# Inserted projections in an attention loop: another order of VectorE's copies, keys staged in SBUF, sums opened ahead of the loop

**Trace summary.** The page is one execution under the profiler, slowest core; times in us unless marked ns, Lnnn a source line. Parts: engine busy times, 40 slices in busy tenths (PEclk is TensorE's granted clock), DMA queues, the critical chain, the costliest instruction groups (busy, mean ns, idle before and its releaser), DMA issues.

```text
span 124.0 us, 3136 instructions; the slowest of 8 cores (120.8 to 124.0 us)
## 1 busy us (share of the span) xinstructions
PE 103.8 (84%) x1241; PEld 58.4 (47%) x1241; DVE 67.3 (54%) x305; ACT 73.8 (59%) x91; POOL 21.8 (18%) x31
## 2 busy tenths in 40 slices
PE   5799859987980999999999999999989996867960
PEld 1255338634530555564555545555545553414750
DVE  5779866987078418655464561222650207786540
ACT  4014624219990428889789799788799997001300
POOL 8423910043103400350000340000000000031000
PEclk9999995589998559999999999999999999999599
DMA  3788301657000034067070070070700000000001
GB/s 78 91 148 252 125 0 36 151 157 170 3 0 0 5 60 114 5 145 214 5 160 15 0 169 5 8 161 5 150 25 0 0 5 0 8 0 0 0 18 33
DMA packets 7620, 7.82 MB, mean 63 GB/s; under 512 B 1060, under 2 KB 6836, under 8 KB 7604
## 3 DMA queue, kind: packets, MB, share of 16 engines
q1 hardware_dynamic: 7172, 7.27, 25.2%
q10 hardware_dynamic: 432, 0.33, 1.4%
HBM read 2.73 MB, written 0.13 MB: 23 GB/s over the span
## 4 chain that ended last, share of the span: by engine, by line
PE 43%; ACT 22%; DVE 20%; DMA 6%; issue 4%; POOL 1%; ACTq 0%; DVEq 0%; SPq 0%
ACT probs L423 21%; PE ps L548 11%; PE ps L564 10%; PE ps L483 5%; PE ps L489 4%; DMA wmod_sb<-wmod_dram 4%; PE ps L648 4%; PE ps L476 2%; DMA K_op<-k_parts 2%; DVE k_parts L788 2%; DVE k_parts L780 2%; PE ps L442 2%; DVE junk L957 1%; DVE sp_tm L764 1%; DVE h_tm L714 1%
## 5 line engine op out<-in xcount | busy, mean ns | idle before, releaser
L423 ACT ACTIVATE probs<-ps 128x1024 f32<-128x1024 f32 x64 | 62.1, 1022 | 15.3 <-PE ps L548 14.9
L564 PE MATMUL ps<-probs,V_op 128*32 128x256 f32 x512 | 35.1, 393 | 1.2 <-ACT probs L423 0.4
L548 PE MATMUL ps<-Q_op,K_op 32*128 32x256 f32 x512 | 24.8, 310 | 7.3 <-DVE vT L775 3.7
L548 PEld LDWEIGHTS ps<-Q_op,K_op 32*128 32x128 f32 x512 | 18.6, 191 | 21.4 <-issue 20.8
L564 PEld LDWEIGHTS ps<-probs,V_op 128*32 128x32 f32 x512 | 13.5, 110 | 13.7 <-ACT probs L423 4.0
L442 PE MATMUL ps<-ones_bf 128*128 128x512 bf16 x61 | 17.4, 426 | 2.9 <-DVE ones_bf L685 1.5
L442 PEld LDWEIGHTS ps<-ones_bf 128*128 128x128 bf16 x61 | 6.1, 107 | 10.8 <-issue 2.9
L328 POOL TENSOR_TENSOR small<-small,half 128x2 f32<-128x2 f32 (+1 forms) x6 | 4.8, 804 | 27.1 <-DVE small L731 27.1
L328 POOL TENSOR_TENSOR pair_root<-pair_in,half 128x4 f32<-128x4 f32 (+1 forms) x6 | 7.3, 1224 | 10.3 <-DVE pair_in L746 10.3
L794 DVE COPY V_op<-ps 128x256 f32<-128x256 f32 x8 | 3.4, 421 | 8.8 <-PE ps L489 8.8
L775 DVE COPY vT<-ps 128x256 f32<-128x256 f32 x8 | 3.4, 422 | 7.3 <-PE ps L476 7.2
(11 more groups left out here) (137 smaller groups left out, 103.8 us busy)
## 6 DMA issues: line engine op xcount, KB each, us to landing
K_op<-k_parts SPq DMA_DIRECT2D x32, 128.0 KB, 2.7
x_tm<-x_dram SPq DMA_DIRECT2D x3, 256.0 KB, 5.6
Q_op<-q_parts SPq DMA_DIRECT2D x5, 64.0 KB, 2.1
x_tm<-x_dram SPq DMA_DIRECT2D x2, 128.0 KB, 3.5
wmod_sb<-wmod_dram SPq DMA_DIRECT2D x1, 256.0 KB, 6.0
w_att_sb<-w_att_dram SPq DMA_DIRECT2D x1, 192.0 KB, 4.9
Q_op<-q_parts ACTq DMA_DIRECT2D x3, 64.0 KB, 2.3
wg_f<-wgt_dram SPq DMA_DIRECT2D x1, 192.0 KB, 2.9
```

What stands on the lines that cost most here:

```text
L423: act.activation(probs[:, j % PROBS, :], score_slot(j), ACT.Exp).then_inc(S["exped"], 1)
L548: ins = pe.matmul(score_slot(2 * pair + i // 2)[:, i % 2, QT * k:QT * (k + 1)], K_op[rows, b, g, P * (t + k):P * (t + k + 1)], Q_op[rows, ...
L564: ins = pe.matmul(sums(g)[32 * i:32 * (i + 1), :], V_op[:, kt, VW * h:VW * h + 32], probs[:, (2 * pair + i // 2) % PROBS, at:at + QT], sta ...
```

**Old kernel.**

- median of 3 runs: 126.81 us (126.64 to 127.22)
- the profiled execution: 126.65 us; span of its slowest core (5) 124.0 us, of the others 120.8 to 122.0 us
- busy on core 5: PE 103.8 us (84%), ACT 73.8 us (59%), DVE 67.3 us (54%), POOL 21.8 us
- Exp of the loop, L423: 64 instructions, 62.1 us, 1022 ns each; ACT idle ahead of them 15.3 us, of which 14.9 us ended by scores (L548)
- PEclk in 40 slices: `9999995589998559999999999999999999999599`
- chain that ended last, by engine: PE 43%, ACT 22%, DVE 20%, DMA 6%

**Computes.**

```python
h = layernorm(x) * (1 + ca) + sa                  # x [2048, 128]
v = log_map_approx(mu, h)                         # clip, sqrt, arccosh: one factor per token
q, k, vv = v @ Wq.T, v @ Wk.T, v @ Wv.T           # 16 heads of 8
g = dynamic_metric(h)                             # two small tanh layers, own tokens
at = softmax((q * g) @ k.T / sqrt(8))             # 2048 x 2048, per head
a = project_static(project_static(mu) + (at @ vv) @ Wo.T * 0.1)
x = x + ga * a
h = layernorm(x) * (1 + cb) + sb
x = x + gb * ((silu(h @ wg.T) * (h @ wu.T)) @ wd.T)
```

**Modification.** The last block of keys is walked in pairs of head groups, so that its second half (half 7) is first read by pair 26, not 25. Half 4 is inserted one pair later. The logarithms stand at other steps. VectorE's work on halves 2 to 7 is written out in another order: the copy of the transposes of half 2 comes ahead of the statistics of later halves and of the factor of half 3. An inserted key bank is copied to `k_full` (128x256, f32, SBUF), which releases the bank (`k_taken`); the high and low parts are made from `k_full`. The two matmuls that open the sums stand ahead of the last warming matmuls, of which there are 2, not 6; of an earlier group of 12 there are 4. ScalarE copies the gates ahead of two of its loads of Q. The first layer norm of the own tokens reads its scale and shift from PSUM, and ScalarE's copies of those come after `hT`. Behind the loop ScalarE makes the squares of the clipped output, and the second layer norm's statistics are taken of columns 1 to 127 while the root of column 0 is under way, and are combined afterwards.

```diff
 BY_HALVES = [(b, g, t) for b in range(NB - 1) for half in range(2) for g in range(NG) for t in (2 * half, 2 * half + 1)]
-BY_GROUPS = [(NB - 1, g, t) for g in range(NG) for t in range(TPB)]
-ORDER = BY_HALVES + BY_GROUPS
+BY_PAIRS = [(NB - 1, 2 * two + g, 2 * half + t) for two in range(2) for half in range(2) for g in range(2) for t in range(2)]
+ORDER = BY_HALVES + BY_PAIRS
...
 INSERT_AT = {}
-for _n, _pairs in ((2, (4, 5, 6)), (3, (7, 8, 9)), (4, (11, 12, 13)), (5, (15, 16, 17)), (6, (19, 20, 21)), (7, (22, 23, 24))):
+for _n, _pairs in ((2, (4, 5, 6)), (3, (7, 8, 9)), (4, (12, 13, 14)), (5, (15, 16, 17)), (6, (19, 20, 21)), (7, (22, 23, 24))):
     for _what, _pair in enumerate(_pairs):
         INSERT_AT[_pair] = (_what, _n)
-LOG_AT = {7: 2, 10: 3, 20: 4, 36: 6}
+LOG_AT = {5: 2, 8: 3, 22: 4, 37: 6}
...
 STARTS = (0, 1, 2, 3, 4, 6)
-(RSTD_A, RSTD_B, Y0_A, Y0_B, PAIR_A, PAIR_B, RSTD_C, RSTD_D, Y0_C, PAIR_C, Y0_D, PAIR_D,
+(RSTD_A, RSTD_B, Y0_A, Y0_B, PAIR_A, PAIR_B, RSTD_C, Y0_C, RSTD_D, PAIR_C, Y0_D, PAIR_D,
  RSTD_REST, Y0_E, PAIR_E, Y0_F, PAIR_F) = range(1, 18)
...
-        def row_gate():
-            return gate_a.unsqueeze(1).to_broadcast([P, NQ, D])
+        def gate_rest():
+            return gate_a[:, 1:D].unsqueeze(1).to_broadcast([P, NQ, D - 1])
...
             pool.memset(plain(shift_none), 0.0).then_inc(S["none_ready"], 1)
+            first_root(2, 2)
             power(RSTD_D, rstd[:, tiles(3)], vare[:, tiles(3)], mhalf[:, 0:2])
-            for n in (2, 3):
-                first_root(n, 2)
-                pair_of_roots(n, 2)
+            pair_of_roots(2, 2)
+            first_root(3, 2)
+            pair_of_roots(3, 2)
             power(RSTD_REST, rstd[:, 2 * TPB:NT], vare[:, 2 * TPB:NT], mhalf[:, 0:2 * TPB])
...
-            act.wait_ge(S["pe_mod"], 1)
+            act.wait_ge(S["h_ready"], 1)
+            act.wait_ge(S["hT_ps"], 1)
+            act.activation(hT[:, :], bank(0)[:, 0:QT], ACT.Identity, bias=mmu_c).then_inc(S["hT_sb"], 1)
             act.activation(ca1, bank(6)[:, 0:D], ACT.Identity, bias=one_c).then_inc(S["scales_ready"], 1)
             act.activation(sa, bank(6)[:, D:2 * D], ACT.Identity).then_inc(S["scales_ready"], 1)
-
-            act.wait_ge(S["hT_ps"], 1)
-            act.activation(hT[:, :], bank(0)[:, 0:QT], ACT.Identity, bias=mmu_c).then_inc(S["hT_sb"], 1)
             for m in range(MH):
...
             load_q(act, 0, 1)
+            act.wait_ge(S["rest_ps"], 1)
+            act.activation(mod[:, 2 * D:4 * D + 2], bank(7)[:, 0:2 * D + 2], ACT.Identity).then_inc(S["gates_sb"], 1)
             load_q(act, 1, 0)
             load_q(act, 1, 1)
-            act.wait_ge(S["rest_ps"], 1)
-            act.activation(mod[:, 2 * D:4 * D + 2], bank(7)[:, 0:2 * D + 2], ACT.Identity).then_inc(S["gates_sb"], 1)
             k_hi(1, bank(4)[:, 0:QT])
...
                 act.preload_act_table_set("exp_and_others")
+                act.wait_ge(S["sp1_ready"], p + 1)
+                for t in range(NQ):
+                    act.activation(sq1[:, t, 1:D], sp1[:, t, 1:D], ACT.Square, accum_out=tail_small[:, 2, t:t + 1])\
+                        .then_inc(S["squared"], 1)
                 act.wait_ge(S["cb1_ready"], 1)
...
                 .then_inc(S["pe_mod"], 1)
-            keep_warm(12, bank(5))
+            keep_warm(4, bank(5))
             pe.wait_ge(S["fixed_in"], 16)
...
+            def open_sums():
+
+                for i in (6, 7):
+                    pe.matmul(bank(i), zero_bf[:, 0:P], ones_bf[:, :], start=True, stop=False)
+
+            pe.wait_ge(S["zero_ready"], 1)
             pe.wait_ge(S["scales_ready"], 2)
...
             pe.wait_ge(S["qg_ready"], 1)
+            pe.wait_ge(S["vT_dve"], 2)
             values(1, bank(5))
+            pe.wait_ge(S["gates_sb"], 1)
+            open_sums()
             pe.wait_ge(S["shift_ready"], 1)
-            keep_warm(6, bank(2))
+            keep_warm(2, bank(2))
...
                     if what == KEYS:
-                        pe.wait_ge(S["k_low"], n + 1)
+                        pe.wait_ge(S["k_taken"], n - 1)
                     if what == VALUES:
...
-                pe.wait_ge(S["zero_ready"], 1)
-                if p == 0:
-                    pe.wait_ge(S["vT_dve"], 2)
-                    pe.wait_ge(S["gates_sb"], 1)
-                else:
+                if p:
                     pe.wait_ge(S["y_ready"], NQ)
-                for i in (6, 7):
-                    pe.matmul(bank(i), zero_bf[:, 0:P], ones_bf[:, :], start=True, stop=False)
+                    open_sums()
                 for pair in range(STEPS // 2 + 1):
...
                 dve.wait_ge(S["k_ps"], n + 1)
-                dve.tensor_copy(k_parts[:, n % 2, 0, :], bank_of(KEYS, n)).then_inc(S["k_hi"], 1)
-                k_low(n, bank_of(KEYS, n))
+                dve.tensor_copy(k_full[:, :], bank_of(KEYS, n)).then_inc(S["k_taken"], 1)
+                dve.wait_ge(S["k_taken"], n - 1)
+                dve.tensor_copy(k_parts[:, n % 2, 0, :], k_full[:, :]).then_inc(S["k_hi"], 1)
+                k_low(n, k_full[:, :])
...
                 moments(tiles(n))
-            dve.wait_ge(S["scales_ready"], 1)
-            centre(0)
-            centre(1)
+            own = h_tm[:, 0:NQ, :]
+            ca_ps, sa_ps = (bank(6)[:, D * i:D * (i + 1)].unsqueeze(1).to_broadcast([P, NQ, D]) for i in range(2))
             dve.wait_ge(S["pow_out"], RSTD_A)
-            dve.wait_ge(S["scales_ready"], 2)
+            for t in range(NQ):
+                vec.did(dve.tensor_scalar(h_tm[:, t, :], x_tm[:, t, :], mv[:, t, 0:1], rstd[:, t:t + 1], ALU.subtract, ALU.mult))
             vec.after()
-            vec.did(normalise(0))
-            normalise(1).then_inc(S["h_ready"], 1)
+            dve.wait_ge(S["pe_mod"], 1)
+            vec.did(dve.scalar_tensor_tensor(own, ca_ps, 1.0, own, ALU.add, ALU.mult))
             vec.after()
+            dve.tensor_tensor(own, own, sa_ps, ALU.add).then_inc(S["h_ready"], 1)
             dve.wait_ge(S["h_ready"], 1)
...
             cosh(0)
+            dve.wait_ge(S["scales_ready"], 2)
             centre(2)
...
             keep_values(1, bank(5)[:, 0:QT])
+            squares(2)
             for t in numbers(tiles(3)):
...
             moments(tiles(3))
-            squares(2)
+            distance(2)
             normal(3)
-            distance(2)
             normalise_and_clip(3, RSTD_D)
...
             factor(2)
+            distance(3)
+            keep_transposes(2, bank_of(TRANSPOSES, 2))
+            to_log(3)
+            split_keys(2)
+            factor(3)
             dve.wait_ge(x_in[4], 16)
...
                 statistics(t)
-            distance(3)
+            keep_values(2, bank_of(VALUES, 2))
             dve.wait_ge(x_in[6], 16)
...
                 statistics(t)
-            to_log(3)
-            factor(3)
             moments(slice(2 * TPB, NT))
-
-            for n in range(2, HALVES, 2):
-                following = n + 2 if n + 2 < HALVES else 0
+            normal(4)
+            keep_transposes(3, bank_of(TRANSPOSES, 3))
+            normalise_and_clip(4, RSTD_REST)
+            split_keys(3)
+            squares(4)
+            keep_values(3, bank_of(VALUES, 3))
+            distance(4)
+            to_log(4)
+            factor(4)
+            keep_transposes(4, bank_of(TRANSPOSES, 4))
+            normal(6)
+            split_keys(4)
+            keep_values(4, bank_of(VALUES, 4))
+            normalise_and_clip(6, RSTD_REST)
+            keep_transposes(5, bank_of(TRANSPOSES, 5))
+            squares(6)
+            split_keys(5)
+            distance(6)
+            keep_values(5, bank_of(VALUES, 5))
+            to_log(6)
+            factor(6)
+            for n in (6, 7):
                 keep_transposes(n, bank_of(TRANSPOSES, n))
-                if following:
-                    normal(following)
                 split_keys(n)
                 keep_values(n, bank_of(VALUES, n))
-                if following:
-                    normalise_and_clip(following, RSTD_REST)
-                keep_transposes(n + 1, bank_of(TRANSPOSES, n + 1))
-                if following:
-                    squares(following)
-                split_keys(n + 1)
-                if following:
-                    distance(following)
-                keep_values(n + 1, bank_of(VALUES, n + 1))
-                if following:
-                    to_log(following)
-                    factor(following)
...
-                arg, x0, var, rs = (tail_small[:, i, :] for i in range(4))
+                arg, x0, var, rs, apart, apart2, base, mean = (tail_small[:, i, :] for i in range(8))
                 dve.wait_ge(S["wo_ps"], p + 1)
-                tail.did(dve.tensor_scalar(sp1[:, :, :], ps[:, 0:NQ, 0:P], 8.0, -8.0, ALU.min, ALU.max))
+                dve.tensor_scalar(sp1[:, :, :], ps[:, 0:NQ, 0:P], 8.0, -8.0, ALU.min, ALU.max).then_inc(S["sp1_ready"], 1)
+                dve.wait_ge(S["sp1_ready"], p + 1)
```

(45 more changed lines are left out.)

**Outcome.** Run time went down by 5.0%.

The changed kernel takes 120.56 us (median of 4 runs, 119.99 to 120.74) against 126.72 us for the kernel before on the same chip (4 runs). The ratio is 0.950, with a 95% interval of 0.946 to 0.955: faster by 6.2 us, where 9.4 us were forecast. 120.56 us lies just above the forecast range of 114.6 to 120.4 us.

The account below looks back on a forecast made before the run. The prediction took the loop to be paced by ScalarE's Exps, losing time where they wait for scores behind inserts. Its terms, 2.5 + 1.5 + 2 + 2.2 + 0.8 + 0.4 = 9.4 us, gave 117.4 us, range 114.6 to 120.4 us.

Parts of the forecast that it names:

- First insert: At pair 5: transposes of half 2 copied ahead, logarithm two steps earlier; pair 5 some 2.5 us sooner against pair 0.
- The clock term: Behind the first insert: a shorter TensorE gap avoids about half the granted clock and gives back about 1.5 us.
- The last load: Load of half 7, 2.59 us, gets one more pair, 1.95 us, to hide in: about 2.2 us.
- the earlier release of the keys: Each inserted key bank freed one subtraction earlier, 0.43 us, on the chain for most of six: about 2 us.
- VectorE's extra copy has room: In the inserts: VectorE's extra copy in SBUF was said to have room; no time was put on it.
- Fewer warming matmuls: Ahead of pair 0: four of six warming matmuls that took 1.86 us leave the path, about 0.8 us.
- The strongest way to slower: Less warming keeps TensorE at half clock through some ten pairs, about 3.0 us each instead of 1.95, ending near 128 us.
- Second layer norm: Behind the loop: the second layer norm hides part of a power, about 0.4 us.

**Why the prediction had the side right and the size too large.**

**The main cause.** The kernel is 6.2 us faster (120.56 against 126.72 us) above all because VectorE, which works in program order, copies the transposes of the first inserted half ahead of statistics and factors that nothing waits for yet. With that order alone, put into the kernel before, it took 121.72 us against 127.17 us, and the stretch from first to last Exp fell from 75.8 to 71.0 us, as far as with the whole change (71.1 us). The copy came 12.5 us after the first Exp before, 8.6 us after it in that run, and 8.4 us after it in the changed kernel. That run also exchanged two powers on GpSimd and moved half 4's inserts and two later logarithms by one or two steps, but by pair 6, before any of half 4, it was already 5.9 us ahead (12.7 against 18.6 us after the first Exp). Between the slowest cores of the two profiled executions the loop is 4.7 us shorter, the rest behind it 2.0 us, and the way to the first Exp 1.2 us longer.

**First insert, 2.5 us by the earlier copy and 1.5 us by the clock: right in size, wrong in one part.** The prediction took the copy's place and the earlier logarithms as one gain. With both, put into the kernel before, the loop (from first to last Exp) took 71.9 us, 3.9 us less than before, against 4.0 forecast. But the earlier logarithms alone took it to 73.1 us, VectorE's order alone to 71.0 us: each shortens the same queue, and on top of the order the logarithms cost 0.9 us, because at step 8 ScalarE stands 1.05 us for one that isn't ready, against 0.28 us at step 10. That 4.0 fits 3.9 is in part luck: at pair 6 that kernel was 5.0 us ahead (13.6 against 18.6 us), and by pair 9 it had lost 1.1 us of this again at the insert of half 3, which the prediction did not weigh; TensorE stood 0.61 us there for the copy of its transposes and 0.61 us for its keys. (The Exp that ended at 34.4 us is the seventh, not the eighth as the prediction has it; nothing in the sum hangs on it.) The clock term was 1.3 us: with the two logarithms alone moved, the cores that fell to half clock behind the first insert needed 73.0 us for the loop, the ones that did not 71.7. In the changed kernel no core falls there (granted clock 1.00 between 30 and 50 us on all eight, 0.83 to 0.91 before). The Trainium skill, in "TensorE: Matmul & The Clock Gate", What's actually happening, says that the default state is throttled and activity releases the throttle. The traces agree: in the kernel before, a product took 1.87 us at half clock, behind a wait of TensorE of 3.69 us, and 1.00 us once work was dense again and the granted clock full.

**The last load, 2.2 us, and the earlier release of the keys, 2 us: the two steps that failed.** Together they were forecast at 4.2 us, and the loop fell by 0.8 us through both, from 71.9 to 71.1 us. On the load, the prediction took the chain's piece of 2.59 us for K's last load as time to be won, though one more pair to hide in is 1.95 us. The chain goes through TensorE's wait; ScalarE, which sets the pace, was busy with the two Exps of the pair before (1.94 us) until after the load had landed, and then stood only 0.62 us, and TensorE's own wait was 0.17 us:

```profile
87.06 1.94 ACT L423 ACTIVATE probs<-ps 128x1024 f32<-128x1024 f32 x2 [0.66 <-PE ps L548]
88.82 0.75 PE L548 MATMUL ps<-Q_op,K_op 32*128 32x256 f32 x16 [0.17 <-DMA K_op<-k_parts]
89.61 13.69 ACT L423 ACTIVATE probs<-ps 128x1024 f32<-128x1024 f32 x14 [0.62 <-PE ps L548]
```

With the last block walked by groups again, and all else changed, the loop took 72.0 us instead of 71.1: the term is 0.85 us in the new kernel, not 2.2. Where the keys are split straight from PSUM it is 0.4 us (71.9 against 71.5). The Trainium skill advises, in "Perfetto Trace Analysis", Optimization Strategy, to find the gaps on the engine that one optimizes for and then what blocks it there. By that reading of ScalarE's gap the trace of before gives 0.62 us.

**Keys released one subtraction earlier, 2 us: 0.4 us.** The prediction counted a subtraction of 0.43 us in most of the six inserts. With the keys split straight from PSUM again and all else changed, the loop took 71.5 us instead of 71.1. The 0.43 us of the subtraction lay mostly beside a product of 1.00 us that TensorE had to do anyway; ScalarE's wait fell by 0.23 us an insert. The sentence that VectorE's extra copy has room was wrong between pairs 9 and 12: two casts of 0.29 us put the factor of half 4 later, and ScalarE waited 0.69 us for its logarithm. Pair 12 starts at 28.3 us with the staging, at 27.7 us without. With the last block by groups the staging is worth nothing (72.0 against 71.9 us).

**Fewer warming matmuls, 0.8 us: there at full clock, lost again at half clock.** The prediction looked only at the four matmuls it took off the path. On cores at full clock they are worth what it said: from the transposes of half 0 to the first Exp it is 9.2 us before (16.24 to 25.47, core 0) and 8.4 us now (16.21 to 24.62, core 3). But the eight taken from the group at 7 us also let TensorE finish earlier and then idle 1.8 to 2.0 us ahead of those transposes, where it had idled 0.65 to 1.1 us. In the profiled executions half clock followed on six of eight cores (on one of eight before), and that way then took up to 11.5 us (core 1). The slowest core had its first Exp at 28.7 us, against 27.5 us before; 0.9 us of this 1.2 us is that its transposes began later (17.14 against 16.24 us), behind its first weights. The slowest core of before had fallen to half clock too, so the comparison of the slowest cores hides most of this cost. With seven more warming matmuls in that gap the kernel took 118.81 us, about 1.3 us less by the ratios. The strongest way to slower that the prediction named, half clock for want of warming, did come about, for 3 to 10 us ahead of the loop and not inside it.

**Second layer norm, 0.4 us: nothing on its own path.** From the start of VectorE's clip to the start of the normalised output it is 4.28 us before and 4.30 us after (cores 1):

```profile
106.80 0.43 DVE L979 TENSOR_SCALAR sp<-ps 128x256 f32<-128x256 f32 x1 [0.20 <-PE ps L600]
...
110.03 0.17 DVE L1001 TENSOR_SCALAR tail_small<-mv 128x2 f32<-128x2 f32 x1
...
111.08 0.60 DVE L1007 TENSOR_SCALAR h<-x,mv,tail_small 128x128 f32<-128x128 f32 x2
```

```profile
104.32 0.43 DVE L1000 TENSOR_SCALAR sp<-ps 128x256 f32<-128x256 f32 x1 [0.20 <-PE ps L614]
...
107.29 0.16 DVE L1024 TENSOR_TENSOR tail_small<-tail_small 128x2 f32<-128x2 f32 x1
...
108.62 0.60 DVE L1033 TENSOR_SCALAR h<-x,tail_small 128x128 f32<-128x128 f32 x2
```

The last instruction ahead of the power (L1001, now L1024) starts 2.97 us after the clip instead of 3.23 us, and the power ends 3.90 instead of 4.17 us after it. But two tests of the sums (`check_sums`) stand ahead of the normalisation in VectorE's order, as they did before; two more small instructions now stand ahead of them, and they end 4.26 us after the clip, against 4.19.

The 2.0 us by which the rest behind the loop shrank between the two slowest cores is mostly another thing: core 5 before ran its feed-forward matmuls partly at half clock, 4.52 us for twelve on the chain against 2.83 us. TensorE's idle time ahead of the last warming matmuls, before (core 5) and after (core 1):

```profile
112.05 0.60 PE L442 MATMUL ps<-ones_bf 128*128 128x512 bf16 x2 [1.08 <-POOL tail_small L359]
```

```profile
108.28 0.60 PE L447 MATMUL ps<-ones_bf 128*128 128x512 bf16 x2 [0.55 <-POOL tail_small L361]
```

This may be the new layer norm's doing, which the prediction did not weigh. Over the profiled executions of the four kernels with the old one, 4, 2, 1 and 0 of eight cores fell to a granted clock of 0.50 some 12 us behind the last Exp; of the four kernels with the new one, where TensorE's idle stretch of 1.08 us is split in two (0.55 and 0.39 us), no core did. It was not run alone, so this is not shown.

**What is left open.** The opening of the sums and both layer norms were not run alone. VectorE's order with the logarithms left alone, the late last block and the longer warming together were not tried.

**What to carry to other kernels.**

Where an engine works in program order, put what frees a bank or feeds another engine ahead of work that is only needed later; here that alone was worth 4.8 us of a loop of 75.8. Price a wait on the engine that sets the pace: a piece of 2.59 us on the chain left a gap of only 0.62 us on ScalarE. Two gains that touch the same wait do not add: undone one at a time they cost 0.4 and 0.85 us, and together they had brought 0.8 us. And when filler matmuls are cut, look at the idle time that opens behind them, up to the next real work.

**What the runs showed of the hardware.**

Whether half clock follows an idle stretch is a matter of chance as well as of length. Counted over the eight cores of each profiled execution, between 15 and 28 us: with TensorE idle 1.8 to 2.0 us ahead of the transposes (the changed kernel; the same with the keys split from PSUM; the same with the last block by groups) 6, 4 and 5 cores fell to half clock; with the idle time of 0.65 to 1.2 us that the kernel before has (that kernel; with VectorE's order and the earlier logarithms; with these logarithms alone; with VectorE's order alone) 1, 3, 4 and 3; with 0.5 us (seven more warming matmuls) 1. The changed kernel thus gives first Exps from 24.6 to 28.7 us on eight cores, and the slowest sets the time, so a gain of the best core counts for little there. The cast of 128x256 on VectorE took 0.42 us from PSUM and 0.29 us from `k_full` in SBUF; the subtraction of that size took 0.42 us with its source in either.
